# A vision transformer layer: weight preparation and chunk loop in one program part, new load order, and other buffers for the last chunk

## The diff under test

`prepare_weights` is gone; what it did now stands in `run_chunks`, in the instruction streams of the engines. Raw weights use buffers that the chunks use later, or (w1, w1t, w2t) the space of `g_hi` and `g_lo`. x of chunk 0 and the token weights are loaded before the big weights, half of the first x_lo is made on DVE, and PE starts with the tokens of chunk 0. The folds of q and k stand around the turning of these tokens, that of v behind the first q and k projection. The absolute values of w2, their mean, both alphas and the signs of w2 are made in `body(0)`. `store_h(0)` stands ahead of the first stack's loads. For the last chunk `y` and `den` lie in `qk`, its sums, y and shares are loaded, inverted and spread at the end of `body(31)`, its residual stays in `h_now`, its projection writes other banks and stands in the middle of the down half of chunk 30.

```diff
-        prepare_weights(nc, locals())
         run_chunks(nc, ctx, sb, locals())
...
+    def y_of(c):
+        return (qk if final(c) else g)[:, KD:2 * KD, :]
...
     @block.sync
         def body(c, ...):
-            if ffn:
+            if ffn and not final(c - 1):
+                store_shares(c - 1)
                 spread_shares(c - 1)
...
+            if final(c):
+                load_h(c)
             if attend:
-                load_y(c)
+                load_sums(c)
+                load_y(c, 0)
+            if final(c):
+                store_shares(c)
+            if attend:
+                load_y(c, 1)
+            if final(c):
+                spread_shares(c)
...
...
+        sp.dma_start(x_raw[:, :, :], w["x_in"][0]).then_inc(x_loaded.sem, 16)
+        sp.dma_start(tok_raw, w["tok_in"]).then_inc(tok_loaded.sem, 16)
+        load_down(0)
+        load_down(1)
...
+        load_down(2)
         load_x(1, 0)
+        sp.dma_start(w1t_raw, w["w1t_in"]).then_inc(w1t_loaded.sem, 16)
+        sp.dma_start(w2t_raw, w["w2t_in"]).then_inc(w2_loaded.sem, 16)
+        for half in range(2):
+            sp.dma_start(w1_raw[half], ...).then_inc(w2_loaded.sem, 16)
+        store_h(0)
         load_x(2, 1)
         ...
         load_stack(0, -1)
-        store_h(0)
...
     @block.tensor
             elif late:
                 for unit in range(16):
                     ffn_down(c - 2, unit)
+                    if final(b) and unit == KH - 1:
+                        project_out(b, 0, attend, front)
+                        project_out(b, 1, attend, front)
...
             if tok:
                 turn_tokens(m)
+            if isinstance(c, int) and c == 0:
+                mean_of_w2()
...
+        pe.wait_ge(tok_split.sem, tok_split.all(0))
         for piece in range(6):
             tokens(0, piece)
+        fold(0, 0)
         turn_tokens(0)
+        fold(0, 1)
+        fold(1, 0)
+        fold(1, 1)
         turn_front(0)
         for k in range(4):
             project_qk(0, k)
+        fold(2, 0)
+        fold(2, 1)
         for piece in range(6):
             tokens(1, piece)
...
     @block.vector
         def body(c, ...):
...
             if front:
                 last_part(n, 1)
+            if isinstance(c, int) and c == 0:
+                prepare_ffn()
             if ffn:
                 split_turned(1, b)
+            if final(b):
+                finish(c - 2)
+            if final(c):
+                invert(c)
             if tok:
                 dve.wait_ge(h_ready.sem, h_ready.all(m))
                 stats_of(0, h_new, range(TILES))
...
+            if final(c):
+                divide(c)
...
+        def prepare_ffn():
+            dve.wait_ge(w2_loaded.sem, w2_loaded.all(0))
+            dve.scalar_tensor_tensor(out=w1t_raw, in0=w2t_raw, scalar=-1.0, in1=w2t_raw,
+                                     op0=ALU.mult, op1=ALU.max).then_inc(abs_done.sem, 1)
...
+            dve.wait_ge(mean_done.sem, mean_done.all(0))
+            dve.tensor_scalar(w["alpha2"][:, :], far[0][:, 0:KD], 1.0 / HID, None, ALU.mult).then_inc(alpha_sum.sem, 1)
+            signs(2, sign2_done, w2t_raw, w["sign2"], late_negative)
```

More of the change, by code:

```diff
@@ L92, in vit_layer @@
         x_hi_done, x_lo_done = Event(ctx, nc, "x_hi_done", 2), Event(ctx, nc, "x_lo_done", 2)
-        prepare_weights(nc, locals())
         run_chunks(nc, ctx, sb, locals())
[L98 to L222, removed]
-            dve.tensor_tensor(w["wc_lo"][:, :, :], wc[:, :, :], w["wc_hi"][:, :, :].bitcast(FP32),
-                              ALU.subtract).then_inc(prep_done, 1)
-            parts = []
-            for s in range(3):
-                for k in range(KD):
-                    at = slice(s * D, (s + 1) * D) if s < 2 else slice(0, D)
-                    parts.append((folded[2 * s + k][:, 0:D], DH ** -0.5 if s == 0 else 1.0,
-                                  (w["wqk_hi"] if s < 2 else w["wv_hi"])[:, k, at],
-                                  (w["wqk_lo"] if s < 2 else w["wv_lo"])[:, k, at]))
-            for n, (psum, scale, hi, lo) in enumerate(parts):
-                dve.wait_ge(fold_done, n + 1)
-                dve.tensor_scalar(hi, psum, scale, None, ALU.mult).then_inc(hi_done, 1)
-                dve.wait_ge(hi_done, n + 3)
-                dve.scalar_tensor_tensor(out=lo, in0=psum, scalar=scale, in1=hi.bitcast(FP32),
-                                         op0=ALU.mult, op1=ALU.subtract).then_inc(prep_done, 1)
-            dve.wait_ge(mean_done, 1)
-            dve.tensor_scalar(w["alpha2"][:, :], mean2[:, :], 1.0 / HID, None, ALU.mult).then_inc(prep_done, 1)
-            dve.wait_ge(prep_done, 2 + 3 + 2 + len(parts) + 1)
@@ L243, in there, with final @@
 def there(chunk):
     return not isinstance(chunk, int) or chunk >= 0
+def final(chunk):
+    return isinstance(chunk, int) and chunk == CHUNKS - 1
 def known(eng, value):
@@ L293, in run_chunks, with den_of, h1_of, raw @@
     g = sb("g", [P, G_SLOTS, N])
-    den, y = g[:, 0:KD, :], g[:, KD:2 * KD, :]
-    g_hi, g_lo = sb("g_hi", [P, KH, N], FP32R), sb("g_lo", [P, KH, N], FP32R)
+    def den_of(c):
+        return (qk if final(c) else g)[:, 0:KD, :]
+    def y_of(c):
+        return (qk if final(c) else g)[:, KD:2 * KD, :]
+    def h1_of(b):
+        return h_now if final(b) else h1
+    with ExitStack() as early:
+        w1t_kept = early.enter_context(nc.sbuf_tensor("w1t_kept", [P, KD * HID], FP32))
+        w2t_kept = early.enter_context(nc.sbuf_tensor("w2t_kept", [P, KH * D], FP32))
+        w1_kept = early.enter_context(nc.sbuf_tensor("w1_kept", [P, KH, D], FP32))
+    g_hi, g_lo = sb("g_hi", [P, KH, N], FP32R), sb("g_lo", [P, KH, N], FP32R)
+    up, up_pair = sb("up", [2 * LATENT, 3, DH]), sb("up_pair", [2 * LATENT, 3, 2 * DH])
+    ones = sb("ones", [P, 1])
+    def raw(tile, first, size):
+        names = " ".join(f"a{i}" for i in range(len(tile.shape) - 1))
+        whole = tile[tuple(slice(None) for _ in tile.shape)]
+        return (whole.rearrange(f"p {names} -> p ({names})") if len(tile.shape) > 2 else whole)[:, first:first + size]
+    PAIRS = HEADS // 2
+    tok_raw = raw(o_sums, 0, KF * D).rearrange("p (k d) -> p k d", k=KF)
+    wc_raw = raw(turned, 0, KD * D).rearrange("p (k d) -> p k d", k=KD)
+    mask_raw = raw(g, KH // 2 * D, 4 * Q)[0:Q, :]
+    down_homes = [[(e_far, 0, PAIRS)], [(values, 0, PAIRS)], [(xn1, 0, PAIRS // 2), (g, PAIRS // 2, PAIRS)]]
+    w1t_raw, w2t_raw = raw(w1t_kept, 0, KD * HID), raw(w2t_kept, 0, KH * D)
+    w1_raw = [w1_kept[:, half * KH // 2:(half + 1) * KH // 2, :] for half in range(2)]
+    early_negative, late_negative = raw(qk, 0, HID), raw(xn1, 0, HID)
+    def down_pair(s, h):
+        for tile, first, last in down_homes[s]:
+            if first <= h < last:
+                return raw(tile, (h - first) * D, D)
     def bank(name):
@@ L308, in run_chunks, with out_of @@
     out_banks, v_banks = [dense[1], far[1]], [score[1], near]
+    def out_of(b):
+        return [score[1], near] if final(b) else out_banks
     turn_banks = [[near, value_bank], [value_bank, score[0]]]
@@ L403, in load_y, with store_shares @@
                 sp.dma_start(sums[32 * j:32 * j + 32, :], o_sums[32 * j + DH:32 * j + DH + 1, :, :]).then_inc(sums_loaded.sem, 16)
+        def load_y(c, odd):
+            hi_split = known(sp, g_hi_done.all(c - 1)) if there(c - 1) else 0
+            lo_split = known(sp, g_lo_done.all(c - 1)) if there(c - 1) else 0
             sp.wait_ge(const_done.sem, CONSTS)
-            if there(c - 1):
+            if there(c - 1) and not final(c):
                 sp.wait_ge(g_hi_done.sem, hi_split)
                 sp.wait_ge(g_lo_done.sem, lo_split)
-            for odd in range(2):
-                for j in range(4):
-                    rows = slice(odd * 64 + j * DH, odd * 64 + (j + 1) * DH)
-                    sp.dma_start(y[rows, :, :], o_sums[32 * j:32 * j + DH, odd:QUADS:2, :]).then_inc(y_loaded.sem, 16)
-        def spread_shares(c):
+            for j in range(4):
+                rows = slice(odd * 64 + j * DH, odd * 64 + (j + 1) * DH)
+                sp.dma_start(y_of(c)[rows, :, :], o_sums[32 * j:32 * j + DH, odd:QUADS:2, :]).then_inc(y_loaded.sem, 16)
+        def store_shares(c):
             ready = known(sp, recip_done.all(c))
@@ L634, in scores @@
                 pe.wait_ge(v_ready.sem, v_ready.count(c, 2))
+            if f == 2 and isinstance(c, int) and c == 1:
+                pe.wait_ge(alpha_sum.sem, alpha_sum.all(0))
             if f == 2 and there(c - 2):
@@ L729, in project_out @@
         def project_out(b, u, attend, front):
-            if u == 0 and there(b - 1):
+            if u == 0 and there(b - 1) and not final(b):
                 pe.wait_ge(out_ready.sem, out_ready.all(b - 1))
@@ L745, in ffn_up @@
         def ffn_up(b, m, tok):
+            if m == 2 and final(b):
+                pe.wait_ge(out_ready.sem, out_ready.all(b - 1))
             if m == 2 and tok:
```

(112 more changed lines are left out.)

80 lines of the change are left out of this document (62 added, 18 removed).

## The program it belongs to

```python
h = patches(x) @ W                                   # [64,196,768] @ [768,256]
n = layernorm(h)
q, k, v = (n @ Wdown_s).reshape(b,t,16,64) @ Wup_s   # s = q, k, v; half of q, k rotated
att = softmax(causal(q @ k.T / sqrt(16)))
h = h + (att @ v) @ Wc
bw = mean(abs(w), axis=1, keepdims=True) * sign(w)   # for w1 [1024,256] and w2 [256,1024]
h = h + gelu(layernorm(h) @ bw1.T + b1) @ bw2.T + b2
```

## Baseline

| | |
|---|---|
| median of 3 runs | 1729.32 us (1728.31 to 1733.75) |
| the profiled execution | 1725.83 us, its span 1724.1 us |
| PE busy | 1568.0 us, 91% of the span |
| DVE busy | 1454.2 us, 84% |
| ACT, POOL busy | 1037.8 us (60%), 681.4 us (40%) |

### Its profile

How to read it: one execution, slowest core, us unless ns; L and a number is a source line. 1 busy time by engine, 2 the same in 40 slices (tenths; PEclk the granted TensorE clock), 3 DMA queues, 4 the chain that set the end, 5 groups by cost and what they waited for, 6 DMA issues and landing times.

```text
span 1724.1 us, 47459 instructions
## 1 busy us (share of the span) xinstructions
PE 1568.0 (91%) x15168; PEld 1421.5 (82%) x15168; DVE 1454.2 (84%) x3114; ACT 1037.8 (60%) x2171; POOL 681.4 (40%) x725
## 2 busy tenths in 40 slices
PE   6657999999999999999999999999999999999774
PEld 6646888888888888888988888888988888888764
DVE  4556899899898998998989988998899889999833
ACT  0234676667666766666666766676667666766441
POOL 2233543444334534444345444543454444432220
PEclk9878999999999999999999999999999999999986
DMA  5234455544444555444445555444445454444311
GB/s 212 85 110 126 128 154 155 159 137 133 134 132 129 151 155 158 140 137 133 137 122 151 155 154 150 134 128 144 123 142 154 152 155 133 129 120 126 111 31 37
DMA packets 128020, 231.02 MB, mean 134 GB/s; under 512 B 31905, under 2 KB 110339, under 8 KB 116867
## 3 DMA queue, kind: packets, MB, share of 16 engines
q1 hardware_dynamic: 127974, 230.42, 44.2%
HBM read 150.42 MB, written 65.07 MB: 125 GB/s over the span
## 4 chain that ended last, share of the span: by engine, by line
PE 50%; DVE 19%; issue 15%; POOL 4%; ACT 4%; DMA 3%; DVEq 1%; SPq 1%; ACTq 0%; POOLq 0%
PE dense L772 9%; PE dense L556 8%; PE score L602 3%; DVE g_hi L1214 3%; PE near L602 3%; DVE g_lo L1217 3%; PE score L653 3%; PE value_bank L722 2%; PE far L653 2%; PE score L619 2%; PE dense L741 2%; DMA g<-shares 2%; PE far L741 2%; DVE qk L1169 2%; POOL e_near L1352 2%
## 5 line engine op out<-in xcount | busy, mean ns | idle before, releaser
L1346 POOL TENSOR_SCALAR_AFFINE_SELECT e_far<-e_far 128x512 f32<-128x512 f32 x256 | 199.3, 778 | 366.3 <-ACT e_far L956 365.3
L1331 POOL TENSOR_TENSOR x_lo<-x_raw,x_hi 128x1176 fp32r<-128x1176 f32 x62 | 165.9, 2698 | 203.2 <-ACT x_hi L887 203.2
L1324 POOL TENSOR_TENSOR rstd<-shifted,minus_half 98x4 f32<-98x4 f32 x64 | 75.0, 1172 | 394.4 <-DVE shifted L1084 394.4
L956 ACT ACTIVATE e_far<-far 128x392 f32<-128x392 f32 x352 | 165.9, 499 | 86.6 <-PE far L686 86.4
L1132 DVE TENSOR_REDUCE negmax<-score 116x2 f32<-116x392 f32 (+1 forms) x384 | 188.8, 524 | 20.8 <-PE score L653 10.9
L772 PE MATMUL dense<-g_hi,sign 128*128 128x392 f32 x512 | 194.5, 380 | 0.2
L1132 DVE TENSOR_REDUCE negmax<-far 116x2 f32<-116x392 f32 (+1 forms) x384 | 187.5, 527 | 5.5 <-PE far L648 5.3
L1352 POOL TENSOR_SCALAR_AFFINE_SELECT e_near<-e_near 68x272 f32<-68x272 f32 x256 | 188.3, 736 | 0.0
L772 PE MATMUL dense<-g_lo,sign 128*128 128x392 f32 x512 | 174.5, 341 | 0.0
L556 PE MATMUL dense<-x_hi,tok_hi 128*128 128x392 f32 x384 | 137.2, 357 | 9.7 <-PEq L101 9.7
L1217 DVE TENSOR_TENSOR g_lo<-g,g_hi 128x392 fp32r<-128x392 f32 x256 | 132.3, 556 | 0.0
(11 more groups left out here) (190 smaller groups left out, 5021.2 us busy)
## 6 DMA issues: line engine op xcount, KB each, us to landing
x_raw<-x_in SPq DMA_DIRECT2D x32, 1176.0 KB, 6.2
parts_kept<-part SPq DMA_DIRECT2D x192, 196.0 KB, 2.4
q_stack<-parts_kept SPq DMA_DIRECT2D x192, 196.0 KB
k_stack<-parts_kept SPq DMA_DIRECT2D x192, 196.0 KB
h_kept<-h_new SPq DMA_DIRECT2D x32, 392.0 KB
g<-o_sums SPq DMA_DIRECT2D x256, 49.0 KB, 2.2
g<-shares SPq DMA_DIRECT2D x128, 98.0 KB
h_now<-h_kept SPq DMA_DIRECT2D x32, 392.0 KB
```

The lines of the kernel that those rows point to most:

```text
L956: act.activation(e_far[:, i % E_SLOTS, 2 * pair:2 * pair + 2, :].rearrange("k h q -> k (h q)"), far_banks[(2 * i + pair) % 3][:, 0:2 * T], ...
L1331: pool.tensor_tensor(x_lo[:, at, :], x_raw[:, at, :], seen(x_hi[:, at, :]), ALU.subtract).then_inc(x_lo_done.sem, 1)
L1346: pool.affine_select(out=tile, in_=tile, compare_op=ALU.is_ge, fill=0.0, base=0, pattern=[[0, 4], [1, P]], channel_multiplier=-1).then_inc ...
```

## Expected

PE, busy over 90% in the middle, was taken to leave gains only at the two ends, where it waits. 25 + 5 - 7 + 13 = 36 us saved, with a little lost to unseen waits, gave 1695 us, range 1683 to 1708.

## Measured

| | before | after |
|---|---|---|
| median | 1731.53 us (1728.31 to 1735.17, 4 runs) | 1683.14 us (1682.15 to 1688.36, 4 runs) |
| the profiled execution, its span | 1725.83 us, 1724.1 us | 1682.95 us, 1681.2 us |
| PE, DVE busy | 1568.0 us, 1454.2 us | 1551.1 us, 1455.5 us |

What follows compares the result with a forecast made beforehand.

Steps and rivals of the forecast that it cites:

- the three gains that were named: Earlier q and k projection at the start, 25 us; chunk 0's h stored early, 5 us; shorter end, 13 us.
- the 36 us of the sum: Whole kernel: 25 us at the start, plus 5 for the store, minus 7 in body(0), plus 13 at the end.
- that projection: Start, chunk 0's q and k projection: begins at about 44 us in place of 68.93, so 25 of 36 us survive.
- The tokens: Start, chunk 0: x expected at about 7 us, split by 13, the tokens from 13 to 21 us.
- The four folds ahead of the projection: Start, on PE: four of the six folds behind the tokens take 14 us, at 7.01 us per pair.
- The signs of w1: Start, on DVE: making them takes 6 us in the chain ahead of the first q and k projection.
- the early store of chunk 0's h: Start: chunk 1's h is ready before attention starts, and DVE reaches the first maxima some 5 us sooner.
- The way to a slower kernel that the forecast named: First chunks: body(0) preparation and low-clock folds and tokens cost over 40 us, ending near 1736 us; chance of slower 0.02.
- The preparation of w2 inside `body(0)`: In body(0): mean of w2 on PE, then its signs on DVE, give back 7 us, as DVE partly idles already.
- The end: Last chunk: y no longer waits for g, projection moves from 1690.95 to about 1677 us, second down half hides: 13 us.
- The middle of the run: Between the two ends: PE is busy over 90% and nothing changes there; no gain counted.

## Review

### Why the prediction held, and at its edge

The forecast was 1695 us with a range from 1683 to 1708; the kernel took 1683.14 us. The direction and the three gains that were named were right, and the gain was larger than the 36 us of the sum: 48 us by the medians. The time is 0.14 us above the lower bound, less than the spread of the kernel's own runs (1682.15 to 1688.36 us), so that it lies inside the range is in part luck.

**The main cause: x of chunk 0 and the token weights are loaded ahead of the large weights.** With these loads alone put back behind the weights, the changed kernel took 1702.8 us, 19.7 us more (16.9 by the profiled executions, 18.8 at the output of chunk 26). ACT then split x at 26.0 us in place of 7.6, and the first q and k projection began at 64.7 us in place of 45.4. The order pays because the preparation no longer stands as a block ahead of the first tokens: before, x was ready at 35.4 us and the tokens began at 49.2, when DVE had ended the preparation. With the loads late, taking it apart gave 4.2 us at the projection; the early loads in the old program were not tried.

The forecast expected that projection at about 44 us, and 25 us gained; the trace has 45.44 us and 23.5 us. It was right that about a third of the tokens' 33.8 us is lost again, as DVE has the signs of w1 to make: PE waited 10.51 us for it. That the time fits so well is luck, as its parts were off to both sides. The tokens began at 15.4 us and not at 13. The four folds ahead of the projection took 9.2 us (1.86 + 1.87 + 5.49) and not 14, and PE had time to spare. The signs of w1 took 8.5 us (0.68 + 1.23 + 3.05 + 3.56) and not 6, because their second half ran beside POOL's x_lo of chunk 1 and took 4.7 us more than the first; the forecast did not see this contention on the chain that PE waits for.

**The second: the last chunk's y has a buffer that is free.** With y and den put back into g, everything else of the new end kept, the kernel took 1695.1 us, 12.0 us more, and the division started at 1659.8 us in place of 1648.1. With the whole end put back it took 1700.1 us, so the end is worth 17 us. The forecast had 13. Of the other 5 us, the traces give 2.8 to the early inversion and shares and 2.3 to the projection's place inside the down half of chunk 30.

**The third: the early store of chunk 0's h.** With it put back behind the first stack's loads the kernel took 1688.7 us, 5.5 us more, and ACT waited 16.60 us for that store again. The traces put it at 3 to 6 us. The forecast had 5.

The way to a slower kernel that the forecast named, a preparation in `body(0)` that holds up the first chunks by more than the start gains, and folds and tokens at the low clock, did not come: the preparation cost 1 to 3 us, and the matmuls of the tokens went from 0.53 to 0.34 us apiece 4 us after their start.

Three terms of the sum were mis-sized, all to the same side.

- The preparation of w2 inside `body(0)` was charged 7 us. Without it the first maximum of chunk 1 came 1.5 us earlier and the execution was 1.0 us shorter; over all kernels with it, the way from chunk 0's first maximum to chunk 1's is 1 to 3 us longer, and at the output of chunk 3 nothing of it shows. Two things were missed. The same work took less time than it had: the mean 4.32 us in place of 6.96, the comparisons and signs of w2 3.8 us (0.68 + 1.23, twice) in place of 4.76 + 1.22. And chunk 1's stack lands at about 124.5 us, so what ends by then costs nothing. The timed runs of that kernel alone would allow 6 us, as the kernel before took 1731.85 us in one series of runs and 1737.18 in the next.
- The end was counted at 13 us. The projection moved by 15.1 us against the sums (34.0 us behind them, then 18.9), not 13; the forecast's own times, from 1690.95 to 1677 us, give 14. Another 2.2 us came where nothing had been moved: from the start of the last up half to the last store it took 17.0 us before and 14.8 us after. The windows of the kernel before and of the changed one, from the projection to the up half, and of the up half (busy us and instructions of PE, PEld, DVE, ACT and POOL, granted clock, DMA share, GB/s):

```profile
1690.90:1703.60 12.70, 6.32 (x32) 5.81 (x32) 5.75 (x17) 0.97 (x2) 1.01 (x1) 0.63 0.00 0
1703.70:1711.90 8.20, 8.09 (x33) 7.75 (x33) 4.20 (x11) 4.76 (x8) 0.00 (x0) 0.71 0.00 0
```

```profile
1650.80:1662.90 12.10, 9.40 (x56) 8.67 (x56) 5.68 (x18) 1.55 (x3) 1.01 (x1) 0.86 0.01 1
1662.90:1669.00 6.10, 5.94 (x32) 5.64 (x32) 5.09 (x13) 4.75 (x7) 0.00 (x0) 1.00 0.22 66
```

  The up half takes 6.1 us at a granted clock of 1.00, the level of 2.4 GHz, behind a stretch that the down half of chunk 30 fills; before it took 8.2 us at 0.71, a mean of the two levels, behind a stretch in which PE was busy for half the time. With the whole end put back it took 8.2 us at 0.69 again, and with only y and den put back 6.1 us at 1.00, behind a stretch with PE busy for 9.79 of 12.40 us; so the faster up half goes with the place of the projection, which leaves a part of the down half to do behind it. The page "TensorE: Matmul & The Clock Gate" of the Trainium skill says, under "What's actually happening", that the throttled state is the default and activity releases it; this pair of stretches agrees.
- The middle of the run, where the forecast had that nothing changes, was put at nothing; this step failed. No instruction of the loop was to get faster, but the stretch between the outputs of chunks 3 and 26 took 1128.6 and 1132.7 us in two executions of the kernel before, and 1126.3 us in the changed one (1125.2 to 1127.4 in the five other kernels with the new program). That is 2 to 6 us, and a part of why the medians are 48 us apart and the first trace pair 43. The kernel before has chunks of 48.95 us and of 49.33 us, 7 long ones of 24 in one execution and 15 in the other, and the long ones are those in which DVE's add of the rotated q took 2.33 us in place of 1.81. In the changed kernel it took 1.37 us and never 2.33. The add marks the pattern; its own length explains only 0.14 of the 0.37 us between a long and a short chunk, counting both adds of a chunk. The same add takes 0.55 us where POOL is idle. The page "SBUF — State Buffer" of the Trainium skill says, under "Who interferes with whom", that a DVE instruction with two SBUF inputs contends with a GpSimd instruction that reads SBUF, and that the order of issue decides which of them blocks; the 0.55, 1.37, 1.81 and 2.33 us of the same add fit that. Why the changed kernel falls into the shorter pattern stays open. Other start times alone are not likely, as the kernel with the late loads, 19 us behind it, keeps the pattern (1126.0 us); other places of its buffers were not tried.

The parts measured one by one, 19.7 + 5.5 + 17.0 us, make 42; taking the preparation apart gave about 4 us more at the first projection, and the middle 2 to 6 us. That makes 48 to 52 us against the 48 measured, with each part known to a few us.

### What to carry to other kernels

At the start of a pipelined kernel, order the loads by who is first in the chain, not by what is prepared first: here 2 MB moved to the front of the queue were worth 19.7 us, once the preparation no longer stood as a block ahead of the first tokens. Look also at what runs beside the work on that chain: half of the signs of w1 took 6.6 us in place of 1.9, because POOL worked at the same time. At the end, look for buffers that only the steady state needs to share: the last chunk has no successor, so a tile of the front stages is free for it, and a wait of 12 us goes. Work that has to be put somewhere costs little beside a DMA chain that ends later anyway; price it by what it delays, not by its length.

### What the runs showed of the hardware that was not expected

- A single profiled execution can hide a few us of a loop: two executions of one program, from different series of runs, differed by 9.3 us, 4.1 of them between chunks 3 and 26, in steps of about 0.37 us per chunk and one of 1.1 us. A DVE add beside POOL's selects has a few fixed durations (1.37, 1.75, 1.81 or 2.33 us in all but a few cases), and which one it falls into can change from chunk to chunk.
- The cast of the token weights took 3.42 us while POOL made x_lo (2.71 us, begun 0.10 us ahead of it); in the kernel before, with POOL idle, it took 0.95 us. The difference is nearly POOL's whole instruction. The signs of w1 show the same: beside POOL's x_lo of chunk 1 a comparison took 3.05 us and not 0.68, and the step behind it 3.56 us and not 1.23.
- The granted clock reads 1.00 at the start of both traces, but their first record of it stands at 19.5 us in the changed kernel and at 52.9 us in the kernel before. In the changed kernel the first matmuls of 128x392 took 0.53 us until 19.5 us and 0.34 us from 19.7 us on, and in the kernel before they went from 0.53 to 0.34 us at 52.9 us; later in that trace they took 0.53 us from 69.0 to 73.2 us at a recorded 0.50. The folds of 128x32 took 0.22 us apiece for over 20 us in the kernel before (7.01 us for 32, the last of the three groups like the first), but 0.116 us behind the tokens (1.86 us for 16). So ahead of the first record the time of an instruction tells the clock, not the column, and the 7.01 us that the forecast took for a pair of folds was their time at the low clock.
